# A decoder layer on one core: a fifth tile of turned probabilities, the last key-weight split moved to GpSimd, one key product moved a slot later

## The diff under test

A fifth tile pT4 is added and the slots take the five tiles in turn (slot s counts through all tiles, 8 b + g). The copy of slot s waits for the value product that read slot s - 5, where it waited for the one that read slot s - 4. GpSimd splits the key weights of group 7 as it does the others, behind the multiplies that it issues in slots 2 and 3 of tile 6, and VectorE no longer does. The first of that group's key products goes from slot 3 to slot 4, where it stands behind the value product.

```diff
@@ -113,6 +113,7 @@
                 qS1 = sb("qS1", [P, 16, P], F32R, r1)
                 v_tok = sb("v_tok", [P, 2, P], F32, r1)
                 v_two = sb("v_two", [P, NG, 2, HD], F32, r1)
+                pT4 = sb("pT4", [P, DM], F32, r1)
             with ExitStack() as r1:
                 with ExitStack() as r6:
                     wq_h = sb("wq_h", [P, NE, KT, P], F32R, r6)
@@ -416,6 +417,9 @@
         SUMMED, MEASURED = (0, 1, 2, 4, 5), (3, 6, 7)
         MEAN_ORDER = (0, 1, 2, 4, 3, 5)
 
+        def prob_tile(s):
+            return pT4[:, :] if s % 5 == 4 else pT[:, s % 5, :]
+
         def value_bank(t):
 
             return t if t < 8 else t - 6 if t < 14 else t - 10
@@ -826,7 +830,7 @@
                 v = v_two[:, :, :, :].rearrange("p g a d -> p (g a d)")
                 for j in range(4):
                     at = 2 * HD * (4 * q + j) - HD * q
-                    mm = pe.matmul(bank[6][32 * j:32 * j + 32, :], v[:, at:at + 2 * HD], pT[:, j, :],
+                    mm = pe.matmul(bank[6][32 * j:32 * j + 32, :], v[:, at:at + 2 * HD], prob_tile(8 * b + 4 * q + j),
                                    start=(q == 0), stop=(q == 1), skip_group_check=True)
                 mm.then_inc(pv_ready, 1)
 
@@ -840,7 +844,7 @@
                     mm.then_inc(oT_used, 1)
 
             KEY_PARTS = {4: ((0, 0),), 5: ((0, 1), (0, 2), (0, 3)), 7: ((1, 0), (1, 1))}
-            LAST_KEY_PARTS = {3: ((0, 0),), 5: ((0, 1), (0, 2)), 6: ((0, 3),), 7: ((1, 0), (1, 1))}
+            LAST_KEY_PARTS = {4: ((0, 0),), 5: ((0, 1), (0, 2)), 6: ((0, 3),), 7: ((1, 0), (1, 1))}
 
             def self_iteration(b):
                 first, last = b == 0, b == NB - 1
@@ -1272,9 +1276,9 @@
                 if s == 0:
                     for i in range(4):
                         act.wait_ge(v_out[i], 64)
-                if counted(2 * b + g // 4):
-                    act.wait_ge(pv_ready, 2 * b + g // 4)
-                act.activation(pT[:, g % 4, :], bank[4 + g % 2][:, :], ACT.Copy).then_inc(pT_copied, 1)
+                if s >= 5:
+                    act.wait_ge(pv_ready, (s - 5) // 4 + 1)
+                act.activation(prob_tile(s), bank[4 + g % 2][:, :], ACT.Copy).then_inc(pT_copied, 1)
 
             def heads_round(b):
                 act.wait_ge(pv_ready, 2 * b + 2)
@@ -1732,7 +1736,7 @@
                         normalise(slot_of(b, g) + 1, (g + 1) % 4)
                     if g == 1 and not first:
                         values_twice(b)
-                    if b + 2 < NB:
+                    if not last:
                         if g == 2:
                             wk_round(b + 1)
                         if g == 3:
@@ -2120,14 +2124,6 @@
                 dve.tensor_scalar(xs[:, b, :], xs[:, b, :], moments[:, i, 0:1], rstd[:, i:i + 1], ALU.subtract,
                                   ALU.mult).then_inc(ln_done, 1)
 
-            def last_key_weights():
-                dve.wait_ge(wk_in, 16 * NG)
-                dve.wait_ge(k_done, 2 * (NG - 1))
-                dve.tensor_copy(wk_h[:, :, :], wk_r[:, :, :]).then_inc(wk_h_ready, 1)
-                dve.wait_ge(wk_h_ready, NG)
-                dve.tensor_tensor(wk_l[:, :, :], wk_r[:, :, :], wk_h[:, :, :].bitcast(F32), ALU.subtract)\
-                   .then_inc(wk_l_ready, 1)
-
             def self_residual(b):
                 dve.wait_ge(oT_used, b + 1)
                 dve.wait_ge(res_in, 16 * (b + 1))
@@ -2141,8 +2137,6 @@
                         mask_and_max(s + 2, (g + 2) % 4, bank[2 + g % 2], SELF_SCALE)
                     if not (last and g == 7):
                         inverse_sums(s + 1, (g + 1) % 4)
-                    if b == NB - 2 and g == 2:
-                        last_key_weights()
                     if first and g in (5, 6):
                         wo_rest(g - 3)
                     if g == 0 and not first:
```

## The program it belongs to

```python
# self-attention: 8 tiles of 128 tokens, 32 heads of 16, 8 key/value heads
scores = einsum('bhsd,bhtd->bhst', rope(xq), rope(keys)) * 0.25
probs  = softmax(where(causal, scores, -inf))
x = layernorm(x + einsum('bhst,bhtd->bhsd', probs, values) @ w_o)
# cross-attention: 32 query heads of 128 in 8 groups, one key head per group
K = ctx @ Wk.T          # its 8 groups are computed inside the self-attention stage
x = layernorm(x + softmax(where(causal, Q @ K.T * 128**-0.5, min)) @ V @ Wd.T)
x = layernorm(x + ffn(x))
```

## Baseline

| | before |
|---|---|
| median of 3 runs | 940.03 us |
| profiled execution, its own time | 941.41 us |
| its span | 939.5 us |
| TensorE (PE) busy over the span | 914.8 us, 97% |
| ScalarE (ACT) / VectorE (DVE) / GpSimd (POOL) busy | 554.7 / 619.0 / 524.5 us |
| granted clock of TensorE | 0.998 |
| TensorE idle before turns (L814), released by the multiply on GpSimd | 8.0 us in 17 cases |
| of these, start of the turn and idle time before it, us | 206.27 0.84; 209.01 0.65; 211.78 0.42; 213.60 0.23; 216.69 0.82; 227.02 0.99; 229.87 0.23; 235.79 0.58 |
| VectorE, split of the last key weights, from 202.32 us | copy 0.40 us (L2126), subtraction 1.41 us (L2128) |
| GpSimd, the same split of groups 0 to 6, median | copy 0.615 us (L1687), subtraction 1.281 us (L1725) |
| GpSimd, multiply of a slot (L1673), mean | 1.098 us |

### Its profile

One profiled execution on the slowest core, in us unless ns is written; L12 is line 12 of the kernel. 1 busy time (PEld: TensorE's weight loads), 2 busy tenths in 40 slices (PEclk: granted clock), 3 DMA queues, 4 the chain that ended last, 5 costly groups with the idle time before them and its releaser, 6 DMA issues.

```text
span 939.5 us, 15939 instructions
## 1 busy us (share of the span) xinstructions
PE 914.8 (97%) x4668; PEld 750.3 (80%) x4668; DVE 619.0 (66%) x2139; ACT 554.7 (59%) x1676; POOL 524.5 (56%) x503
## 2 busy tenths in 40 slices
PE   9999999998999999999999999999999999999996
PEld 6877777766688878888888888888877888888885
DVE  4655666666447565747656575675888898777656
ACT  4239888888545655655556565475566445555535
POOL 0526666645167465556556546554256498877513
PEclk9999999999999999999999999999999999999999
DMA  7697666653132232422424324142322233321102
GB/s 245 178 245 161 152 149 141 150 129 125 40 102 62 85 118 85 146 85 62 139 80 130 85 77 154 51 146 63 106 103 91 89 135 135 111 103 57 46 0 90
DMA packets 95669, 104.53 MB, mean 111 GB/s; under 512 B 6497, under 2 KB 70113, under 8 KB 94561
## 3 DMA queue, kind: packets, MB, share of 16 engines
q1 hardware_dynamic: 95424, 103.26, 37.8%
q10 hardware_dynamic: 160, 0.26, 0.1%
HBM read 90.92 MB, written 12.58 MB: 110 GB/s over the span
## 4 chain that ended last, share of the span: by engine, by line
PE 73%; DVE 8%; issue 6%; ACT 5%; POOL 4%; DMA 3%; SPq 1%; POOLq 0%; DVEq 0%; ACTq 0%
PE bank L659 14%; PE bank L661 13%; PE bank L660 13%; PE bank L931 5%; PE bank L993 4%; PE bank L990 4%; PE bank L992 4%; PE bank L1151 3%; PE bank L1149 3%; PE bank L1150 3%; ACT prob L1265 3%; PE bank L941 2%; POOL prob L1673 2%; PE bank L814 2%; DVE prob L2063 1%
## 5 line engine op out<-in xcount | busy, mean ns | idle before, releaser
L1673 POOL TENSOR_TENSOR prob<-prob,rinv 128x512 f32<-128x512 f32 x128 | 140.5, 1098 | 251.3 <-DVE rinv L2071 251.2
L1265 ACT ACTIVATE prob<-prob,nmax 128x128 f32<-128x128 f32 x512 | 198.5, 397 | 24.0 <-DVE nmax L2063 24.0
L2063 DVE CUSTOM_DVE_ANT_0 prob<-bank,consts 128x128 f32<-128x128 f32 x512 | 117.7, 286 | 51.0 <-issue 50.9
L659 PE MATMUL bank<-wd_h,aT_h 128*128 128x512 f32 x256 | 101.0, 395 | 3.8 <-DVE aT_l L2229 3.1
L2236 DVE TENSOR_TENSOR xs<-bank,xs 128x512 f32<-128x512 f32 x64 | 44.0, 688 | 85.6 <-PE bank L661 85.6
L1265 ACT ACTIVATION_READ_ACCUMULATOR prob<-prob,nmax 128x1 f32 x512 | 99.9, 195 | 0.0
L660 PE MATMUL bank<-wd_l,aT_h 128*128 128x512 f32 x256 | 99.7, 390 | 0.0
L661 PE MATMUL bank<-wd_h,aT_l 128*128 128x512 f32 x256 | 99.7, 389 | 0.0
L1351 ACT ACTIVATE aT_h<-bank 128x512 fp32r<-128x512 f32 x64 | 38.1, 595 | 85.3 <-PE bank L661 83.5
L2229 DVE TENSOR_TENSOR aT_l<-bank,aT_h 128x512 fp32r<-128x512 f32 x64 | 44.0, 687 | 38.3 <-ACT aT_h L1351 36.0
L931 PE MATMUL bank<-kT,qc 128*128 128x128 f32 x512 | 67.4, 275 | 0.0
(11 more groups left out here) (222 smaller groups left out, 2637.7 us busy)
## 6 DMA issues: line engine op xcount, KB each, us to landing
cw<-fw_dram SPq DMA_DIRECT2D x56, 192.0 KB, 2.8
cm<-fm_dram SPq DMA_DIRECT2D x56, 192.0 KB, 3.1
fw<-fw_dram SPq DMA_DIRECT2D x21, 512.0 KB, 3.9
fm<-fm_dram SPq DMA_DIRECT2D x21, 512.0 KB, 4.8
qS<-q_scratch SPq DMA_DIRECT2D x32, 256.0 KB, 4.7
wd_r<-wd_dram SPq DMA_DIRECT2D x32, 256.0 KB, 4.9
wraw<-wq_dram SPq DMA_DIRECT2D x12, 512.0 KB, 4.6
v_scratch<-v_st SPq DMA_DIRECT2D x16, 256.0 KB, 3.2
```

Of the source, the lines that this page charges most:

```text
L659: pe.matmul(out, lh, rh, start=first, stop=False)
L1265: a = act.activation(prob[:, i, e, :], prob[:, i, e, :], ACT.Exp, bias=nmax[:, i, e:e + 1], scale=-1.0, accum_out=rsum[:, i, e:e + 1])
L1673: pool.tensor_tensor(prob[:, i], prob[:, i], bcast(rinv[:, i, :], P, True), ALU.mult)\
L2063: m = dve.tensor_tensor_reduce(prob[:, i, e, :], score_bank[:, bass.ts(e, P)], cmask, -scale, 3.4e38, ALU.add, ALU.min, nmax[:, i, e:e + 1])
```

## Forecast, written ahead of the run

TensorE was taken to bound tiles 2 to 5 and to be short of work only in the last two tiles. Gains of 0.9, 0.3 and 0.3 us, 1.5 us (0.16%) in sum, gave 938.6 us, range 937.2 to 940.1.

## On the chip

Change in run time: -0.19%.

The changed kernel takes 938.24 us (median of 17 runs, 937.22 to 940.52), the kernel before, beside it, 940.21 us (17 runs, 939.5 to 941.45). The ratio is 0.9981, 95% interval 0.9974 to 0.9987: faster by 0.19%, or 1.8 us by the ratio (the medians lie 1.97 us apart). A second comparison, five rounds, gave 939.38 against 941.29 us and the ratio 0.9981 again (0.9971 to 0.9990).

The account below looks back on a forecast made before the run.

Parts of the forecast that it names:

- Only part of ScalarE's wait counts: Slot 4's copy waited 12.2 us for value products in 8 cases; in tiles 2 to 5 ScalarE running ahead gains nothing.
- Tile 0: First self-attention tile, with TensorE idle 1.57 us in 9: some 0.3 us to be gained.
- Tiles 2 to 5: Self-attention bound by TensorE, 21.77 busy of 22 us; ScalarE, at 19.1, can run ahead without moving the end.
- Tile 6 and the head of tile 7: About 0.9 us of five TensorE gaps of 2.96 us goes, as slot 6's exponentials start about 0.9 us earlier.
- strongest way to a slower end: GpSimd's split delays slot 5's multiply, or the key product delays slot 7's chain; two 0.7 us delays, no gain: 941.5 us.
- The split of the last key weights on GpSimd: Some 1.9 us fits between multiplies with 0.9 to 2 us idle ahead; without VectorE's split slot 4 gains some 0.2 us.
- Tile 7: Second half of the last self-attention tile: perhaps 0.3 us gained of its gaps of 0.23 and 0.58 us.
- That the gain stays: What is gained in self-attention, 1.5 us in sum, stays, as TensorE is the limit behind.

## Looking back

### Why the prediction was right in its sum and wrong in where it lay

The cause of the gain of 1.8 us (ratio 0.9981, interval 0.9974 to 0.9987) is the fifth tile of turned probabilities. Self-attention has tiles 0 to 7 of 128 tokens, each in slots 0 to 7 of four heads; a turn is TensorE's transposition of a slot's probabilities, and the stage is the time from the turn of slot 0 of tile 0 to that of tile 7, 152.05 us before and 150.29 after. With the fifth tile alone the kernel took 938.53 us against 941.16 (ratio 0.9976, 0.9967 to 0.9984), and the stage was 1.91 us shorter; with the two edits on the key weights alone the ratio was 1.0002 (0.9991 to 1.0014).

938.6 us was predicted and 938.24 measured, but the terms didn't hold one by one. Predicted were 0.3 us in tile 0, nothing in the tiles behind it, 0.9 in tile 6 and 0.3 in tile 7, together 1.5; the stage shows 0.78, 0.49, 0.49 and nothing, together 1.76. The first two were too small by 0.97 us and the last two too large by 0.71. That the sum came so near is luck.

- Only part of ScalarE's wait counts. It was said that most of the 12.2 us that ScalarE waited for value products buys nothing, as TensorE is the limit. That holds: 12.2 us of waits for value products went and 1.76 us came, and ScalarE now waits 9.4 us for the turns, 1.8 before.
- Tile 0. Predicted 0.3 us, beside the statement that TensorE is short of work only in the last two tiles; measured 0.78, the largest piece. This term was under-sized, and it was drawn from the wrong stretch: it took 0.3 of the 1.57 us that TensorE is idle between 66 and 75 us, but these lie before the turns of slots 1 and 2, 0.91 and 0.66 us, and are 0.93 and 0.67 after. What went is idle time of 0.62 us before the turn of slot 6 at 81.35 us, two slots behind the copy that waited, outside that stretch: this turn came 16.71 us behind that of slot 0 and now comes 15.94 behind it. The copy that waited held up ScalarE's exponentials, these VectorE's reciprocal, and that GpSimd's multiply, for which the turn waits. With the copy's wait for the value products put back in all tiles but 0, tile 0 still took 20.91 us (20.94 changed, 21.72 before). That it is larger here than elsewhere because ScalarE also splits output weights (0.62 us) between copy and exponentials is read from the timeline, not isolated by a run.
- Tiles 2 to 5. They were called bound by TensorE, with nothing to gain, at 21.77 busy of 22 us; tile 1 had no term. Tiles 1 to 5 gained 0.49 us, 0.10 each, and lost it again, and 0.16 more, when the wait was put back. The step that failed is reading the busy share as a bound: in these tiles the busy time itself fell by 0.51 us (108.07 to 107.56) with the same matmul records. It is the chain of tile 0 with more slack: before, slot 6's multiply on GpSimd started 0.08 us behind a reciprocal that had waited 0.19 us for ScalarE's exponentials; now the reciprocal is done 0.28 us ahead of it.
- Tile 6 and the head of tile 7. Predicted 0.9 us, measured 0.49. ScalarE's exponentials of slot 6 did come earlier against the turn of slot 4, by 0.76 us (1.52 us behind it, 2.28 before), close to the 0.9 that was said, but an earlier start of the exponentials was counted as a shorter tile one for one. The fifth tile alone gained 0.71 us. What took 0.2 of it back is what the prediction had as its strongest way to a slower end: the moved key product, ahead of the scores of slot 7. In tile 6 the move, beside the fifth tile, made 20.43 us into 20.86: VectorE's masks of slot 7 started 0.70 us later against the turn of slot 4, and the multiply of slot 6, whose reciprocal VectorE makes behind them, 0.48 us later. In the changed kernel the gap of 0.65 us before the turn of slot 5 is filled and the gap before that of slot 4 is 1.62 us from 0.84, both as said, but the gap before the turn of slot 7 rose from 0.23 to 0.48.
- The split of the last key weights on GpSimd. It was to fit between multiplies. It does: slot 5's multiply started 1.65 us behind slot 4's turn, 1.64 before. Slot 4's turn came 10.53 us behind slot 0's in place of 10.72, which is the 0.2 us that was said for VectorE's earlier reciprocal. But the weights are ready late: with the first key product left in slot 3, TensorE stood for 3.11 us and tile 6 took 22.17.
- Tile 7. Predicted 0.3 us, measured none: its eight turns span 21.25 us before, 21.21 after, and 21.18 with the wait put back. Its gaps of 0.23 and 0.58 us are 0.23 and 0.57. ScalarE's copy no longer waits its 1.42 us, but the multiply of slot 6 stands behind a reciprocal that VectorE has in order behind the masks of slot 7, and those start 3.52 us after slot 4's turn in both kernels. The rows of the changed kernel are:

```profile
229.35 0.40 ACT L1269 ACTIVATE prob<-prob,nmax 128x128 f32<-128x128 f32 x1 [0.49 <-DVE nmax L2067]
...
231.09 0.29 DVE L2067 CUSTOM_DVE_ANT_0 prob<-bank,consts 128x128 f32<-128x128 f32 x1 [1.69 <-issue]
...
231.93 0.17 DVE L2075 RECIPROCAL rinv<-rsum 128x4 f32<-128x4 f32 x1
...
232.19 1.25 POOL L1677 TENSOR_TENSOR prob<-prob,rinv 128x512 f32<-128x512 f32 x1 [0.85 <-DVE rinv L2075]
```

- That the gain stays. It was said that nothing behind takes it back. The stage is 1.76 us shorter and the time 1.8. With the wait put back in all tiles but 0 the stage was still 0.84 us shorter than before, so the 0.8 us of tile 0 is there 130 us later.

Left open: the times follow the stages only to about 1 us. With the whole change but the first key product in slot 3 the stage was 0.25 us shorter than before, and the ratio was 1.0010 (1.0001 to 1.0019); eight of its ten runs record a granted clock of 0.995 to 0.997, where the changed kernel's mostly record 0.998 or more, which may be a part of it and was not isolated. What follows the stage took 721.9 to 723.0 us in eight traces, with no order by kernel.

### What to carry to other kernels

A wait on an engine with slack is worth only what arrives at the engine that limits, and it may arrive one or two slots later: follow the copy, the exponentials, the reciprocal and the multiply to the turn, and look for the idle time there, tile by tile, since one tile with extra work on the engine (here tile 0) can hold half of the gain. Filling a gap with work taken from ahead of it is not free when the next stage's inputs are made behind that work. A limiting engine that is busy for 99% of a stretch may still gain: 0.51 us of TensorE's busy time in five such tiles went with a wait. Cut the trace at one recurring instruction and take differences: over 130 us such lengths repeated to 0.08 us here, where times of whole runs scatter over 2 us and more.

### What the runs showed of the hardware

VectorE's subtraction for the last key weights, 128 x 512 with both inputs in SBUF, took 1.41 us in the kernel before, and GpSimd's multiply ahead of it 1.13:

```profile
202.48 1.13 POOL L1673 TENSOR_TENSOR prob<-prob,rinv 128x512 f32<-128x512 f32 x1 [0.93 <-DVE rinv L2071]
...
202.75 1.41 DVE L2128 TENSOR_TENSOR wk_l<-wk_r,wk_h 128x512 fp32r<-128x512 f32 x1
```

The same form on the output weights, in tile 0, started before the multiply; then it took 0.66 us, and the multiply took 1.40 (1.04 us in most slots, at most 1.25 outside tile 0):

```profile
79.74 0.66 DVE L2008 TENSOR_TENSOR wo_l<-wo_r,wo_h 128x512 fp32r<-128x512 f32 x1
79.90 1.40 POOL L1673 TENSOR_TENSOR prob<-prob,rinv 128x512 f32<-128x512 f32 x1 [0.83 <-DVE rinv L2071]
```

Whichever came second paid. The first multiply ends at 203.61 us and the subtraction 0.55 us behind it; the second multiply (79.90 to 81.30) ends 0.90 us behind the subtraction's end at 80.40. The Trainium skill, page "SBUF — State Buffer", section "Who interferes with whom", says that a VectorE instruction with two SBUF inputs contends with a GpSimd instruction that reads SBUF; its section on the two separate sides of SBUF says that the one that starts first holds the shared ports for its whole instruction. The trace agrees in both directions, with the extra 0.75 and 0.36 us; behind the first one's end the second took 0.55 and 0.90 us, a little less than the 0.66 and 1.04 of the same form elsewhere. The two kernels with the fifth tile in which VectorE splits the last key weights show 1.41 us too.
